# Two edge stages of a graph network: visits unrolled, waits on constants, visit words loaded eight at a time

**Profiler page.** The page is one execution under the profiler, slowest core; times in us unless marked ns, Lnnn a source line. Parts: engine busy times, 40 slices in busy tenths (PEclk is TensorE's granted clock), DMA queues, the critical chain, the costliest instruction groups (busy, mean ns, idle before and its releaser), DMA issues. The chain is left out here.

```text
span 3736.9 us, 66653 instructions
## 1 busy us (share of the span) xinstructions
PE 2610.3 (70%) x9732; PEld 1578.0 (42%) x9733; DVE 1752.0 (47%) x5125; ACT 870.2 (23%) x2011; POOL 1349.8 (36%) x1326
## 2 busy tenths in 40 slices
PE   3676888856666666667798897898656666666666
PEld 1232445455555555554444444444333333333334
DVE  8998222234444444443346346346434444444444
ACT  1333222201111111111110310310333333333332
POOL 3000000024444444441574574576144344344440
PEclk9999777765555555555899999899755555555556
DMA  0000000032222222221111111111211111111110
GB/s 7 2 0 18 1 0 0 0 89 67 69 64 69 66 67 68 66 69 39 30 17 11 13 17 10 12 17 14 98 37 34 34 34 34 34 35 34 33 35 23
DMA packets 198833, 127.83 MB, mean 34 GB/s; under 512 B 137260, under 2 KB 182108, under 8 KB 197747
## 3 DMA queue, kind: packets, MB, share of 16 engines
q0 software_dynamic: 40224, 60.17, 7.0%
q1 hardware_dynamic: 152745, 59.97, 6.3%
q10 hardware_dynamic: 5803, 7.08, 0.7%
HBM read 107.59 MB, written 13.34 MB: 32 GB/s over the span
## 5 line engine op out<-in xcount | busy, mean ns | idle before, releaser
L1543 PE MATMUL ps<-adj,small 125*128 (+1 forms) x3150 | 632.4, 357 | 0.0
L1716 POOL DMA_INDIRECT adj<-h_rows,adj x416 | 393.7, 946 | 573.7 <-DVE adj L1787 490.7
L923 POOL DMA_INDIRECT work<-p_rows,small x416 | 393.7, 946 | 516.5 <-DVE work L999 342.3
L1268 POOL DMA_INDIRECT edge_rows<-pay,small x425 | 514.7, 1211 | 129.5 <-issue 128.0
L1908 PE MATMUL ps<-adj 128*128 128x125 f32 x928 | 275.5, 450 | 386.8 <-DVE work L1797 377.2
L1091 PE MATMUL ps<-work 128*128 x1024 | 311.5, 460 | 216.0 <-DVE work L984 142.8
L1908 PEld LDWEIGHTS ps<-adj 128*128 128x128 f32 x928 | 215.3, 322 | 546.4 <-issue 546.4
L1543 PEld LDWEIGHTS ps<-adj,small 125*128 125x128 bf16 x3150 | 311.5, 99 | 275.6 <-issue 13.5
L1102 PE MATMUL ps<-small,work 128*128 128x64 f32 x1024 | 277.9, 427 | 118.2 <-issue 118.2
L1091 PEld LDWEIGHTS ps<-work 128*128 128x128 f32 x1024 | 237.3, 322 | 263.0 <-issue 263.0
L1102 PEld LDWEIGHTS ps<-small,work 128*128 128x128 f32 x1024 | 237.4, 322 | 185.9 <-issue 185.9
(11 more groups left out here) (307 smaller groups left out, 3295.3 us busy)
## 6 DMA issues: line engine op xcount, KB each, us to landing
work<-dst_all SPq DMA_DIRECT2D x256, 64.0 KB
work<-edge_attr SPq DMA_DIRECT2D x256, 64.0 KB
edge_rows<-pay,small POOLq DMA_INDIRECT x425
work<-p_rows,small POOLq DMA_INDIRECT x416
adj<-h_rows,adj POOLq DMA_INDIRECT x416
adj<-adj SPq DMA_DIRECT2D x232, 24.0 KB
pay<-edge_pay SPq DMA_DIRECT2D x106, 46.9 KB
work<-x_kept SPq DMA_DIRECT2D x2, 1562.5 KB, 6.5
```

What stands on the lines that cost most here:

```text
L923: eng.indirect_dma_start(gathered[:, at:at + D], None, p_rows[:, :], bass.IndirectOffsetOnAxis(ap=src_i[:, c:c + 1], axis=0)).then_inc(s_g ...
L1268: eng.indirect_dma_start(edge_rows[:, :], bass.IndirectOffsetOnAxis(ap=place[:, k:k + 1], axis=0), pay[:, k * ROW:(k + 1) * ROW], None).th ...
L1543: ins = eng.matmul(ps[:, j, 0:cw], parts[k][:, i * D:(i + 1) * D], cols, start=first and i == 0, stop=last and i == 2, skip_group_check=True)
L1716: eng.indirect_dma_start(gathered[:, at:at + D], None, h_rows[:, :], bass.IndirectOffsetOnAxis(ap=row3_i[:, c, DST_C:DST_C + 1], axis=0)). ...
```

**Old kernel.**

- time, median of 3 runs: 3703.25 us (3700.39 to 3707.31)
- profiled execution, own time: 3738.64 us
- its span: 3736.9 us, 66653 instructions
- TensorE: 2610.3 us busy (70%)
- VectorE: 1752.0 us (47%)
- GpSimd: 1349.8 us (36%)
- ScalarE: 870.2 us (23%)
- mean granted TensorE clock: 0.687

**Computes.**

```python
# x: (3125, 128) f32; row, col = src, dst: (53125,) i32, dst sorted
# L1, the edge network
msg_in = concatenate([x[row], x[col], edge_attr_64], axis=1)
h = relu(msg_in @ W1.T + b1)
messages = h @ W2.T + b2
agg = segment_sum(messages, col, num_segments=3125)
...
# L3, the continuous filter: idx_i, idx_j, rcut_ij = src, dst, edge_weight
h = x @ W_in.T + b_in
Wij = shifted_softplus(edge_attr_20 @ W_f.T + b_f) * rcut_ij[:, None]   # softplus(x) - log 2
x_ij = h[idx_j] * Wij
agg = segment_sum(x_ij, idx_i, num_segments=3125)
return shifted_softplus(agg @ W_out.T + b_out)
```

**Modification.** Both stages are written out visit by visit. Waits compare with constants wherever the count is known when the program is built, the counts that stood for visits before the first are gone, and so are most of the no-ops. Words are loaded eight at a time, with checks of their range left out, and hold the column of the pair instead of the pair. The tile of a visit is also put into a table of numbers on all partitions, so that an instruction takes it from a fixed column. The edge loads of the node-edge stage have three buffers instead of four. In the filter stage the one-hot matrix is made in one step from the node number, without the weight; the cutoff weight multiplies the message, in two instructions of 128 columns instead of one of 256, and the logarithm takes half of its argument, so that the subtraction of log 2 is part of it.

```diff
-KB, RING, LAG = 4, 4, 2
-EDGE_VISITS, SLOTS = PAIRS + NT - 1, 8
-assert PAIRS == 2 * TP and VISITS == 256 and EDGE_VISITS % KB == 0 and N - (MT - 1) * MW < MW
+KB, RING, LAG = 3, 4, 2
+EDGE_VISITS, SLOTS, DEPTH = PAIRS + NT - 1, 8, 4
+assert PAIRS == 2 * TP and VISITS == 256 and EDGE_VISITS % 8 == 0 and N - (MT - 1) * MW < MW
...
-    def load_visit(eng, v):
-        at = v if isinstance(v, int) else nc.s_assert_within(v, 0, VISITS - 1)
-        return eng.value_load(visit[0:1, bass.ds(at, 1)], min_val=0, max_val=((MT - 1) << 8) + PAIRS - 1)
-    def quads_of(eng, body):
-        body(0, True, False)
-        with eng.Fori(1, VISITS // KB - 1) as i:
-            body(i * KB, False, False)
-        body(VISITS - KB, False, True)
+    def visits_of(eng, v, n):
+        at = visit[0:1, max(v, 0):min(v + n, VISITS)]
+        _, words = nc.values_load_multi_w_load_instructions(
+            at, engines=[eng.engine], min_val=0, max_val=(MT - 1) * 512 + PAIR * (PAIRS - 1),
+            skip_runtime_bounds_check_because="each word is made of a pair below PAIRS and a tile below the tile count")
+        return dict(zip(range(max(v, 0), min(v + n, VISITS)), words))
+    WITHIN = "both parts of a visit's word are bounded by the way the table is made"
+    def column_of(word):
+        return nc.s_assert_within(word & 511, 0, PAIR * (PAIRS - 1), skip_runtime_bounds_check_because=WITHIN)
+    def slot_of(word, slots):
+        return nc.s_assert_within(word & (PAIR * (slots - 1)), 0, PAIR * (slots - 1),
+                                  skip_runtime_bounds_check_because=WITHIN)
+    def tile_of(word):
+        return nc.s_assert_within(word >> 9, 0, MT - 1, skip_runtime_bounds_check_because=WITHIN)
...
+            for v in range(VISITS):
+                if v % 8 == 0:
+                    words = visits_of(eng, v, 8)
+                c, b = column_of(words[v]), v % KB
+                if v >= KB:
+                    eng.wait_ge(s_prod, v - KB + 1)
+                eng.dma_start(kmat[b][0:MW, :].bitcast(I32),
+                              a["dst_all"].rearrange("(o e) -> o e", o=1)[:, bass.ds(c * EW, PAIR * EW)]
+                              .to_broadcast([MW, PAIR * EW])).then_inc(s_km[b], 16)
+                eng.dma_start(kmat[b][MW:128, :],
+                              a["edge_attr_64"][:, bass.ds(c * EW, PAIR * EW)]).then_inc(s_km[b], 16)
...
-            def hots(v, b, word, i):
-                g, w = pair_of(word), tile_of(word)
-                eng.wait_ge(s_km[b], i)
+            def hots(v, word):
+                b, c = v % KB, column_of(word)
+                eng.wait_ge(s_km[b], 32 * (v // KB + 1))
+                eng.tensor_scalar(kmat[b][0:MW, :], kmat[b][0:MW, :].bitcast(I32), node[:, 0:1], tile_v[0:MW, v:v + 1],
+                                  ALU.subtract, ALU.is_equal).then_inc(s_ht, 1)
+                if v >= 2:
+                    eng.wait_ge(s_tot, v - 1)
+                for k in range(PAIR):
+                    ins = eng.tensor_scalar(hot[v % 2][:, k * MW:(k + 1) * MW], iota, tile_v[:, v:v + 1],
+                                            dst_f[:, bass.ds(c + k, 1)], ALU.add, ALU.is_equal)
+                ins.then_inc(s_hot, 1)
...
+            words = visits_of(eng, 0, 8)
+            hots(0, words[0])
+            for v in range(VISITS):
+                if v % 8 == 6 and v + 2 < VISITS:
+                    words = {k: words[k] for k in words if k >= v - 1}
+                    words.update(visits_of(eng, v + 2, 8))
+                if v + 1 < VISITS:
+                    hots(v + 1, words[v + 1])
+                add(v, words[v])
+                if v:
+                    collect(v - 1, words[v - 1])
+            collect(VISITS - 1, words[VISITS - 1])
...
-            def hots(v, b, word):
-                g, w = pair_of(word), tile_of(word)
-                eng.wait_ge(s_tot, v + 1)
-                eng.nop(nofuse=True)
-                eng.tensor_scalar(rel[b], row3[:, bass.ds(g * PAIR, PAIR), SRC_C], tile_lo[:, bass.ds(w, 1)], None,
-                                  ALU.subtract).then_inc(s_rel, 1)
-                eng.wait_ge(s_rel, v + 1)
+            def hots(v, word):
+                c = column_of(word)
+                if v >= DEPTH:
+                    eng.wait_ge(s_tot, v - DEPTH + 1)
+                for k in range(PAIR):
+                    ins = eng.tensor_scalar(hot[v % DEPTH][:, k * P:(k + 1) * P], iota, tile_v[:, v:v + 1],
+                                            rows_t[:, bass.ds((c + k) * ROW + SRC_C, 1)], ALU.add, ALU.is_equal)
+                ins.then_inc(s_hot, 1)
...
+            def message(v, word):
+                b, c, at = v % DEPTH, column_of(word), slot_of(word, SLOTS)
+                eng.wait_ge(s_ln, v + 1)
+                eng.scalar_tensor_tensor(soft[b], PROD[b], 0.0, soft[b], ALU.max, ALU.add).then_inc(s_sp, 1)
+                eng.wait_ge(s_sp, v + 1)
+                eng.wait_ge(s_gd, nc.s_assert_within((word & 511) >> 1, 0, PAIRS - 1,
+                                                     skip_runtime_bounds_check_because=WITHIN) + 1)
                 eng.nop(nofuse=True)
                 for k in range(PAIR):
+                    ins = eng.scalar_tensor_tensor(msg[b][:, k * D:(k + 1) * D], soft[b][:, k * D:(k + 1) * D],
+                                                   rows_t[:, bass.ds((c + k) * ROW + RCUT_C, 1)],
+                                                   gathered[:, bass.ds((at + k) * D, D)], ALU.mult, ALU.mult)
+                ins.then_inc(s_msg, 1)
...
-                eng.activation(soft[b], soft[b], ACT.Ln, bias=one[0:EW, :]).then_inc(s_ln, 1)
+                eng.activation(soft[b], soft[b], ACT.Ln, bias=half[0:EW, :], scale=0.5).then_inc(s_ln, 1)
...
```

More of the change, by code:

```diff
@@ L797, in edge_mlp @@
     kmat = [l_(128, PAIR * EW) for _ in range(KB)]
-    node_id, iota = l_(MW, MT), l_(EW, MW)
+    tile_v = l_(EW, VISITS)
+    node, iota = l_(MW, 1), l_(EW, MW)
     QW_AT, R_AT = 4 * N - MT * MW - MT * D, 4 * N - MT * MW
@@ L969, in _ @@
             eng.memset(R, 0.0).then_inc(s_clear, 1)
[L970 to L973, removed]
+            eng.wait_ge(s_place, 3)
             eng.wait_ge(s_tab, 1)
             eng.wait_ge(s_f, 1)
-            eng.wait_ge(s_q, NQ)
+            step(eng.tensor_tensor(tile_v, tile_v, PASSED, ALU.subtract))
+            step(eng.tensor_scalar(tile_v, tile_v, float(MW), None, ALU.mult))
@@ L983, in hots, with add @@
+            def add(v, word):
+                eng.wait_ge(s_gd, nc.s_assert_within((word & 511) >> 1, 0, PAIRS - 1,
+                                                     skip_runtime_bounds_check_because=WITHIN) + 1)
+                eng.wait_ge(s_prod, v + 1)
+                if v >= 2:
+                    eng.wait_ge(s_tot, v - 1)
                 eng.nop(nofuse=True)
-                eng.tensor_scalar(kmat[b][0:MW, :], kmat[b][0:MW, :].bitcast(I32), node_id[:, bass.ds(w, 1)], None,
-                                  ALU.is_equal).then_inc(s_ht, 1)
+                eng.tensor_tensor(rows[v % 2], PROD[v % 2], gathered[:, bass.ds(slot_of(word, RING) * D, PAIR * D)],
+                                  ALU.add).then_inc(s_add, 1)
@@ L986, in hots, with collect @@
+            def collect(v, word):
                 eng.wait_ge(s_tot, v + 1)
[L987 to L996, removed]
-                eng.wait_ge(s_tot, v + 1)
[L998 to L1027, removed]
@@ L1029, in _ @@
-            quads_of(eng, body)
+                if v:
+                    eng.wait_ge(s_r, v)
+                r = R[:, bass.ds(tile_of(word) * MW, MW)]
+                eng.tensor_tensor(r, r, SUM[v % 2], ALU.add).then_inc(s_r, 1)
+            words = visits_of(eng, 0, 8)
[7 more added lines that the diff above has]
+                add(v, words[v])
+                if v:
+                    collect(v - 1, words[v - 1])
@@ L1038, in _ @@
                 eng.activation(stage[g], ps[0:P, g % 4, 0:len(tiles) * D], ACT.Copy).then_inc(s_p, 1)
[L1040 to L1046, removed]
+            for v in range(VISITS):
+                eng.wait_ge(s_add, v + 1)
+                eng.activation(rows[v % 2], rows[v % 2], ACT.Relu).then_inc(s_relu, 1)
         @block.tensor
@@ L1074, in _ @@
                 ins.then_inc(s_qrow, 1)
-            for s, n in ((s_prod, KB), (s_tot, 2)):
-                for _ in range(n):
-                    eng.nop(nofuse=True).then_inc(s, 1)
             eng.wait_ge(s_q, NQ)
@@ L1082, in _, with products, total @@
             eng.nop(nofuse=True)
-            def products(v, b):
-                w = tile_of(load_visit(eng, v))
+            def products(v, word):
+                b, w = v % KB, tile_of(word)
                 eng.wait_ge(s_ht, v + 1)
-                eng.wait_ge(s_add, v + 1)
-                eng.nop(nofuse=True)
+                if v >= 2:
+                    eng.wait_ge(s_add, v - 1)
                 for k in range(PAIR):
```

(177 more changed lines are left out.)

111 lines of the change are left out of this document (41 added, 70 removed).

**Effect.** The edit saved 14.5% of the run time.

The changed kernel takes 3167.37 us (median of 4 runs, 3164.59 to 3168.45) against 3705.28 us before: a ratio of 0.8548, 95% interval 0.8533 to 0.8563, or 538 us less; its profiled execution spans 3165.5 us.

What follows compares the result with a forecast made beforehand. The node-edge stage was taken as bound by its circle, the filter stage by VectorE's pace, with GpSimd's gathers limiting both from below. Savings of 123 and 260 us, 383 us in all, from 3705.28 gave 3320 us, range 3190 to 3450.

Steps and rivals of the forecast that it cites:

- The loop boundary stalls VectorE: branch and word loads.: Node-edge stage: the loop boundary every fourth visit costs 0.44 us per visit on average, which goes when unrolled.
- The circle of the node-edge stage stays; 0.1 us off it for no-ops; 3.05 us per visit.: Node-edge stage: sum, one-hot pair, addition, Relu, next sum takes 3.09 us; a visit falls from 3.53 to about 3.05 us.
- The term of 123 us: Node-edge stage: predicted saving, 256 visits times 0.48 us.
- 3.05 us per visit in the filter stage, with friction; 260 us.: Filter stage: a visit falls from 4.17 to 3.05 us with friction, saving 232 x 1.12 = 260 us.
- three floors: Filter stage, per visit: VectorE could reach about 2.7 us, TensorE 2.6 us, GpSimd 2.45 us.
- Eight loads in a row give 0.05 us back.: Node-edge stage: eight word loads in a row give back perhaps 0.05 us per visit of the boundary saving.
- A higher share of busy time may raise TensorE's clock.: Both edge stages: TensorE's busy share, 65% and 61%, might rise enough for a higher grant; left to the range's low end.
- The strongest way to the other side,: Both edge stages: "issue" time is loads and register work, growing to 2.0 us; 155 us lost, about 3860 us; slower 0.03.

**Why the forecast had the direction right and the size wrong.**

**The main cause.** Ahead of each visit (one pair of edge groups with one tile of nodes, 256 in the node-edge stage and 232 in the filter stage) the engines' queues held register work: the load of the visit's word, a range check of that word, masks, and checks of pair and tile. In the kernel with only the loops written out a load takes 0.30 us on VectorE's queue and the check behind it 0.21, and VectorE idles 1.0 us ahead of a plain visit, 2.26 where three words are loaded. The change took most of this work out. The range checks are the largest part that was tried by itself, and the prediction counted nothing for them: put back alone into the changed kernel, they cost 287 of the 538 us (3453.9 against 3167.4 us); left out alone, from the old kernel with its loops written out, they bring 248 us (3617.9 to 3370.2 us), and VectorE's idle time ahead of a visit falls from 347.5 to 127.7 us and from 328.6 to 147.1 us in the two stages. That share is not fixed. Loading the words by eight and each only once, with the checks of the loaded words left out but those of pair and tile kept, brought 291 us in that same old kernel (3617.9 to 3326.8 us), while grouping the loads is worth 25 us in the changed kernel, without any checks. What one part saves depends on what still stands in the queue.

**The whole sum, step by step.** Writing out the loops alone brought 86 us (3704.1 to 3617.9); leaving out the checks 248 us more (3370.2); all the rest but the grouping of loads 178 us (3192.0, the changed kernel with each word loaded by itself); the grouping of loads 25 us (3167.4). In another order the steps have other sizes. Of the 178 us only one part was tried by itself: undoing the new form of the filter's message in the finished kernel changed nothing that can be told (3169.3 us). How the rest splits between repeated loads, no-ops, merged waits, the table of tile numbers and three edge buffers was not tried.

**"The loop boundary stalls VectorE: branch and word loads."** Half right. Every fourth visit of the node-edge stage did stand out, with 3.07 us of idle time against 1.1 to 1.2. But with the loop written out 2.26 us were still there, since three words were still loaded at that place, each followed by its check. The branch itself is 0.056 us on VectorE's queue and 0.21 us on TensorE's in the trace of the kernel before (medians over the 62 turns of the node-edge stage's loop), small against 3.07 us. The Trainium skill (Advanced Engine Details and Errata, Control Flow Timing) puts a compare-and-branch at about 0.11 us; the two records lie on either side of that.

**"The circle of the node-edge stage stays; 0.1 us off it for no-ops; 3.05 us per visit."** The mechanism held. The circle (sum, one-hot pair, addition, Relu, next sum) is intact and went from 3.09 to 2.90 us, its four busy times unchanged, so the hand-overs lost 0.19 us, not 0.1; visits average 2.94 us. The term of 123 us measured 151.

**"3.05 us per visit in the filter stage, with friction; 260 us."** This is the step that failed: 126 of the 155 missing us are here. The prediction took the highest of three floors (VectorE 2.7 us, TensorE 2.6, GpSimd 2.45) and added 0.35 us of friction; a visit takes 2.51 us. The friction, 81 us over 232 visits, did not come: TensorE is busy 199.4 of 200 us and starts its sums every 2.50 to 2.51 us, even while VectorE pauses 1.82 us for a load of eight words. That several buffers between the engines make this possible is argued; their number was not varied. The floor of VectorE, 2.7 us, was too high, which is the other 44 us: without checks VectorE takes 2.22 us for an ordinary visit and about 2.45 on average with the loads, an estimate from the rows, so that TensorE comes last. With all checks put back into the changed kernel, an ordinary visit takes 2.67 us (3015.41 to 3018.08 us of that trace), and the pause for a load of eight and its checks grows to 4.19 us. TensorE's lead is a narrow one: with each word loaded by itself, and no checks, a visit takes 2.62 us and the kernel 3192.0 us.

**"Eight loads in a row give 0.05 us back."** They are one load instruction for eight registers. In the node-edge stage the size was right: 13.7 us of idle time over 256 visits, 0.05 us each. In the filter stage it was 56.2 us over 232 visits, 0.24 us each, since the load takes 1.85 us there instead of 0.60; TensorE's pace hides it.

**"A higher share of busy time may raise TensorE's clock."** It did not in these stages. The granted clock stayed at 0.50, the 1.2 GHz level, with TensorE busy 70% in the one and 99.7% in the other. So the time below the range, whose low end was left to a higher clock, is not the clock's, and in the filter stage what is left is mostly TensorE at 1.2 GHz.

**The strongest way to the other side,** that the "issue" time is not the loop but loads and register work, and that it grows in blocks of eight and straight-line code, to a loss of 155 us. Its first half is what the runs showed, since only 86 of the 538 us came with the loop. The loss did not come, because the change took most of that work out. Blocks do stall in part: 1.82 us of idle time at every eighth visit of the filter stage in the changed kernel, and 4.19 us with all checks in place.

**What to carry to other kernels.**

Idle time marked "issue" was, in these two stages, time in the engine's own queue, and what stands there can be read from the program and from the records of the queue: count the register loads, range checks, masks and no-ops ahead of the first real instruction before giving the time to a loop. A check on a value read at run time has its own time in the queue and costs nothing only while the engine's last instruction covers it; behind a load, and most of all in a block behind a load of many words, it outlasted that instruction here (4.19 us of idle time, 1.82 without the checks). And when queue overhead goes and there are several buffers between the engines, the range of a forecast should reach down to the floor of the busiest engine: in the filter stage that floor was the time per visit, without an allowance for friction.

**What the runs showed of the hardware.**

Work in an engine's queue runs under the instruction that is still executing, and what outlasts that instruction shows as idle time. With the loops written out, the load of a word on VectorE's queue starts with the addition ahead of it (both at 1206.86 us) and outlasts it by 0.09 us; the check behind it and those of pair and tile follow, and the next instruction starts after 1.01 us of idle time. One word takes 0.30 us to load, on VectorE and TensorE alike. In the changed kernel with single loads and no checks this leaves 0.11 us of idle time per visit in the node-edge stage and 0.30 us in the filter stage.

A load of eight words is one instruction of 0.60 us on VectorE in the node-edge stage, but of 1.85 us in the filter stage of the changed kernel. The old kernel with its loops written out loads its words of the filter stage by eight in 0.61 us; why the changed kernel needs three times as long was not tried.

The granted clock was 0.50 through the filter stage with TensorE's matmuls busy 199.42 of 200 us, all in float32, while the softmax aggregation that lies between the two edge stages had 0.97 from 2200 to 2400 us of the span. The Trainium skill (TensorE: Matmul & The Clock Gate, Part 1) says that the lower clock is the default and that activity releases it. The filter stage does not agree with that, going by the busy time of the rows; the reason was not tried.
